# Last attention layer: projections from rounded parts, value sums in two PSUM banks; last expert's output tile by tile

## The diff under test

The rounded high part of the inputs and of the three weights is made on ScalarE, the low part (whole minus high) on VectorE, and queries, keys and values are each three products high x high, high x low, low x high. The bank of the value sums becomes two, and the ring of the other products goes from three banks to two. The addition of the output bias to h is split in two and goes between the softplus steps of the first chunk. The last expert's down product goes tile by tile. Some tensors move: `oT` and `recip` lie in a tensor that was free, and `decay` is freed earlier.

```diff
+        x_parts = sb("x_parts", [P, 2, 2, DK, CT], F32R)
+        w_parts = sb("qkv_parts", [P, 2, 3, DK, D], F32R)
...
-    made = ps[:, 6, 0:2 * R].rearrange("p (v r) -> p v r", v=2)
-    ring = [7] if softmax else [7, 4, 5]
+    MADE = 1 if softmax else 2
+    made = [ps[:, 6 - b, 0:2 * R].rearrange("p (v r) -> p v r", v=2) for b in range(MADE)]
+    ring = [7] if softmax else [7, 4]
...
+                elif layer > 0:
+                    if (name, m) == ("q", 0):
+                        done(pe, x_split, c + 1)
+                    if c == 0:
+                        done(pe, w_split, 1)
+                    for k in range(DK):
+                        last = product(nc, bank(job)[:, 0:CT], [w_parts[:, v, "qk".index(name), k, m * P:(m + 1) * P] for v in range(2)],
+                                       [x_parts[:, c % 2, v, k, :] for v in range(2)], k == 0, k == DK - 1)
...
-                            lhs, rhs = S.xT[:, k, c * CT + i * R:c * CT + (i + 1) * R], weight(core, "v3", DK)[:, k, :]
...
+                            last = product(nc, bank(job)[0:R, b * D:(b + 1) * D], [x_parts[:, c % 2, v, k, rows] for v in range(2)],
+                                           (w_parts[:, 0, 2, k, :], w_parts[:, 1, 2, k, :]), k == 0, k == DK - 1)
...
-                if u >= 1:
-                    done(pe, S.o_copied, u)
+                if u >= MADE:
+                    done(pe, S.o_copied, u - MADE + 1)
...
+            def x_lows(c):
+                done(dve, x_rounded, c + 1)
+                nc.vector.tensor_tensor(x_parts[:, c % 2, 1], S.xT[:, :, tokens(c)], x_parts[:, c % 2, 0].bitcast(F32),
+                                        ALU.subtract).then_inc(x_split.sem, 1)
...
+                w_lows(0, slice(0, 2))
+                x_lows(0)
+                w_lows(1, slice(2, 3))
...
-            nc.vector.tensor_tensor(S.h[:, :, :], S.h[:, :, :], row(core, f"o{layer}", R).unsqueeze(1).broadcast_to([R, IMAGES, D]),
-                                    ALU.add)
...
+                x_lows(1)
                 for step in range(3):
                     for n in (0, 1):
                         softplus(0, n, step)
+                    if step < 2:
+                        eight = slice(8 * step, 8 * step + 8)
+                        nc.vector.tensor_tensor(S.h[:, eight, :], S.h[:, eight, :],
+                                                row(core, "o3", R).unsqueeze(1).broadcast_to([R, 8, D]), ALU.add)
...
+                    if not softmax and at == 4 and c + 2 < CHUNKS:
+                        x_lows(c + 2)
...
+            def last_down(e):
...
+                for r in range(CR):
+                    cols = slice(r * P, (r + 1) * P)
+                    for k in range(HK):
+                        if r == 0 and k % 2 == 0:
+                            pe.wait_ge(S.hid_ready.sem, S.hid_ready.value(e, k // 2 + 1))
+                        last = product(nc, ps[:, 4 + r, 0:D], (hid[:, 0, k, cols], hid[:, 1, k, cols]),
+                                       (w2[:, 0, k, :], w2[:, 1, k, :]), k == 0, k == HK - 1)
+                    last.then_inc(S.out_ready.sem, 1)
```

More of the change, by code:

```diff
@@ L936, in image_attention @@
     weights = sb("weights", [R, WB, HALF, R])
-    recip = sb("recip", [P, R])
-    oT = sb("oT", [P, 2, DK, CT])
-    shifts = sb("move_shifts", [P, DK, QUAD])
     if softmax:
+        recip = sb("recip", [P, R])[:, :]
+        oT = sb("oT", [P, 2, DK, CT])
+        shifts = sb("move_shifts", [P, DK, QUAD])
         probs = sb("probs", [R, 2, HALF, R])
@@ L945, in image_attention @@
         soft = sb("soft", [P, 2, 4, DK, CT])
+        oT = S.yT[:, 0, :].rearrange("p (b k t) -> p b k t", b=2, k=DK)
+        recip = S.yT[:, 1, 0:R]
+        x_parts = sb("x_parts", [P, 2, 2, DK, CT], F32R)
+        w_parts = sb("qkv_parts", [P, 2, 3, DK, D], F32R)
+        whole_w = S.late[:, ATT["q3"][0] - FIRST:ATT["q3"][0] - FIRST + 3 * DK * D].rearrange("p (w k n) -> p w k n", w=3, k=DK)
     ps = S.ps
@@ L977, in image_attention @@
             S.scored, S.shifted, S.exponent, S.rows_turned, S.expanded, S.valued, S.o_copied, S.soft_ready, S.part_ready)
-    for s in used + tuple(S.bank_free):
+    x_rounded, x_split, w_rounded, w_split = S.moved, S.top_ready, S.all_ready, S.scale_ready
+    for s in used + (x_rounded, x_split, w_rounded, w_split) + tuple(S.bank_free):
         s.turns(0)
@@ L1039, in value_rows @@
                     done(pe, S.hidden_ready, c + 1)
+                elif c == 0:
+                    done(pe, w_split, 2)
                 at = LAT["v0"][0]
@@ L1042, in value_rows @@
                     i = 2 * half + b
[L1043 to L1046, removed]
-                            lhs, rhs = S.xT[:, k, c * CT + i * R:c * CT + (i + 1) * R], weight(core, "v3", DK)[:, k, :]
-                        last = nc.tensor.matmul(bank(job)[0:R, b * D:(b + 1) * D], lhs, rhs, start=k == 0,
-                                                stop=k == (0 if layer == 0 else DK - 1))
+                    rows = slice(i * R, (i + 1) * R)
+                    if layer == 0:
+                        last = nc.tensor.matmul(bank(job)[0:R, b * D:(b + 1) * D], latT[:, i * R:(i + 1) * R], S.lat[:, at:at + D],
+                                                start=True, stop=True)
+                    else:
+                        for k in range(DK):
+                            last = product(nc, bank(job)[0:R, b * D:(b + 1) * D], [x_parts[:, c % 2, v, k, rows] for v in range(2)],
+                                           (w_parts[:, 0, 2, k, :], w_parts[:, 1, 2, k, :]), k == 0, k == DK - 1)
                 last.then_inc(S.projected.sem, 1)
@@ L1087, in unit_values @@
                             lhs = (vals[:, c % 2, i, m * HALF // 2 + a], units_of)[v][:, 2 * odd:2 * odd + 2, :]
-                            last = nc.tensor.matmul(made[32 * a:32 * a + 32, v, :], lhs.rearrange("p c d -> p (c d)"),
+                            last = nc.tensor.matmul(made[u % MADE][32 * a:32 * a + 32, v, :], lhs.rearrange("p c d -> p (c d)"),
                                                     weights[:, u % WB, 2 * a + odd, :], start=odd == 0, stop=odd == 1)
@@ L1168, in unit_scale @@
                     done(dve, S.projected, number["out", 1, c - 2] + 1)
-                nc.vector.reciprocal(recip[:, :], made[:, 1, :])
+                nc.vector.reciprocal(recip, made[u % MADE][:, 1, :])
                 dve.drain()
-                nc.vector.tensor_tensor(oT[:, c % 2, m, image(u)], made[:, 0, :], recip[:, :], ALU.mult).then_inc(S.o_copied.sem, 1)
+                nc.vector.tensor_tensor(oT[:, c % 2, m, image(u)], made[u % MADE][:, 0, :], recip, ALU.mult).then_inc(S.o_copied.sem, 1)
                 dve.drain()
@@ L1192, in softplus, with w_lows @@
                         nc.vector.tensor_tensor(stat[:, c % 2], x, e, ALU.subtract).then_inc(S.queries_ready.sem, 1)
+            def x_lows(c):
+                done(dve, x_rounded, c + 1)
+                nc.vector.tensor_tensor(x_parts[:, c % 2, 1], S.xT[:, :, tokens(c)], x_parts[:, c % 2, 0].bitcast(F32),
+                                        ALU.subtract).then_inc(x_split.sem, 1)
+            def w_lows(n, which):
+                done(dve, w_rounded, n + 1)
+                nc.vector.tensor_tensor(w_parts[:, 1, which], whole_w[:, which], w_parts[:, 0, which].bitcast(F32),
+                                        ALU.subtract).then_inc(w_split.sem, 1)
             dve.wait_ge(S.weights_in.sem, 96)
@@ L1201, in _ @@
                 dve.sem_inc(S.pads_ready.sem, 1)
-            nc.vector.tensor_tensor(S.h[:, :, :], S.h[:, :, :], row(core, f"o{layer}", R).unsqueeze(1).broadcast_to([R, IMAGES, D]),
-                                    ALU.add)
-            if not softmax:
+            if softmax:
+                nc.vector.tensor_tensor(S.h[:, :, :], S.h[:, :, :], row(core, "o0", R).unsqueeze(1).broadcast_to([R, IMAGES, D]),
+                                        ALU.add)
+            else:
+                x_lows(1)
                 for step in range(3):
@@ L1300, in unit_turned, with x_highs, w_highs @@
                 act.sem_inc(S.expanded.sem, 1)
+            def x_highs(c):
+                if c >= 2:
+                    done(act, S.projected, number["v", 1, c - 2] + 1)
+                nc.scalar.activation(x_parts[:, c % 2, 0], S.xT[:, :, tokens(c)], ACT.Copy).then_inc(x_rounded.sem, 1)
+            def w_highs(which):
+                nc.scalar.activation(w_parts[:, 0, which], whole_w[:, which], ACT.Copy).then_inc(w_rounded.sem, 1)
             act.wait_ge(S.weights_in.sem, 96)
@@ L1305, in _ @@
                 done(act, S.pads_ready, 1)
+            else:
+                act.wait_ge(S.last_in.sem, 32)
+                w_highs(slice(0, 2))
+                x_highs(0)
+                w_highs(slice(2, 3))
+                x_highs(1)
             for job in head_jobs:
@@ L1326, in _ @@
                             widen(c + 1)
```

(19 more changed lines are left out.)

## What the kernel has to compute

```python
h = h + _L3_attn_ref(_layernorm(h), Wq, bq, Wk, bk, Wv, bv, Wo, bo)
# softplus(q), softplus(k), causal, 16 heads of 16; each sum is divided by its weights' sum
h = h + _L3_ffn_ref(_layernorm(h), w_router, w1, w2, bias)
# in it, for 8 experts of 384 rows each:
h = jax.nn.gelu(jnp.einsum('ech,ehf->ecf', xb, w1))
y = jnp.einsum('ecf,efh->ech', h, w2)
out = zeros.at[src].add(flat_w * yv)
```

## Where the time went without the edit

| | us |
|---|---|
| median of 3 runs | 1433.69 (1433.22 to 1433.94) |
| profiled execution, its own time | 1432.57 |
| span of the profile | 1430.5 |
| TensorE busy, whole span | 1062.5 |
| VectorE busy, whole span | 916.4 |
| chunk at 1112.2 to 1145.5 us: TensorE, VectorE, ScalarE busy | 30.49, 26.39, 12.82 of 33.30 |
| same chunk, mean granted TensorE clock | 0.84 |

### One profiled run, no edit

The page is one execution under the profiler, slowest core; times in us unless marked ns, Lnnn a source line. Parts: engine busy times, 40 slices in busy tenths (PEclk is TensorE's granted clock), DMA queues, the critical chain, the costliest instruction groups (busy, mean ns, idle before and its releaser), DMA issues. The chain is left out here.

```text
span 1430.5 us, 20887 instructions
## 1 busy us (share of the span) xinstructions
PE 1062.5 (74%) x7694; PEld 746.2 (52%) x7694; DVE 916.4 (64%) x1783; ACT 540.4 (38%) x928; POOL 193.0 (13%) x147
## 2 busy tenths in 40 slices
PE   6789873699178766602799999868966986369996
PEld 5445542466044336602545556658933544259996
DVE  4677675465546648877676556544577786767774
ACT  0554432133046644875324333343334330213331
POOL 0000000476110000000001011100000000026662
PEclk9799785799579976855799899869968898569998
DMA  6000007422400000000000000010000000335552
GB/s 211 1 2 1 1 2 301 154 80 78 91 1 1 2 1 1 0 0 0 17 0 1 1 0 1 1 59 25 0 1 1 2 1 1 103 125 159 146 145 45
DMA packets 21844, 63.12 MB, mean 44 GB/s; under 512 B 3816, under 2 KB 14151, under 8 KB 19024
## 3 DMA queue, kind: packets, MB, share of 16 engines
q1 hardware_dynamic: 13248, 44.35, 9.4%
q0 software_dynamic: 7584, 12.99, 3.9%
q10 hardware_dynamic: 912, 4.45, 0.9%
HBM read 51.24 MB, written 11.98 MB: 44 GB/s over the span
## 5 line engine op out<-in xcount | busy, mean ns | idle before, releaser
L1061 PE MATMUL ps<-wide,stat 64*96 64x384 f32 x256 | 69.3, 624 | 12.6 <-ACT wide L1287 10.0
L358 PE MATMUL ps<-con,xn 96*128 96x96 f32 x192 | 32.7, 370 | 57.9 <-DVE xn L427 57.9
L2780 POOL DMA_INDIRECT yT<-rows,row_source x24 | 41.9, 1745 | 248.2 <-DVEq L1985 199.7
L2711 ACT ACTIVATE gelu_out<-ps 128x768 f32<-128x768 f32 x32 | 26.1, 815 | 130.4 <-PE ps L273 120.8
L2949 PE MATMUL ps<-x_cut,down_parts 128*128 128x384 f32 x96 | 19.1, 365 | 74.5 <-DVE x_cut L3136 74.5
L278 ACT ACT_TABLE_LOAD x32 | 41.1, 1283 | 83.2 <-PEq L998 55.6
L600 PE MATMUL ps<-late_w,xT 128*96 128x512 f32 x128 | 62.0, 625 | 7.1 <-DVEq L682 7.1
L1169 DVE RECIPROCAL recip<-ps 128x96 f32<-128x96 f32 x64 | 48.1, 751 | 29.2 <-PE ps L1088 26.7
L2579 POOL DMA_INDIRECT xT<-rows,source x31 | 34.4, 1110 | 225.7 <-DVEq L2534 215.2
L358 PEld LDWEIGHTS ps<-con,xn 96*128 96x128 f32 x192 | 28.2, 204 | 63.1 <-DVE xn L427 55.4
L1088 PE MATMUL ps<-weights,vals 96*32 96x96 f32 x1024 | 38.6, 274 | 28.9 <-DVE oT L1171 28.8
(11 more groups left out here) (438 smaller groups left out, 2937.8 us busy)
## 6 DMA issues: line engine op xcount, KB each, us to landing
w_raw<-in_moe SPq DMA_DIRECT2D x16, 1024.0 KB, 5.4
expert_raw<-in_moe SPq DMA_DIRECT2D x8, 768.0 KB, 7.6
late_w<-in_att SPq DMA_DIRECT2D x1, 3072.0 KB, 27.1
rows_back<-made SPq DMA_DIRECT2D x8, 384.0 KB, 8.6
raw_w<-in_raw SPq DMA_DIRECT2D x1, 2304.0 KB, 16.8
expert_w<-in_moe SPq DMA_DIRECT2D x1, 2048.0 KB, 7.7
patches<-in_patches ACTq DMA_DIRECT2D x2, 768.0 KB, 8.9
patches<-in_patches SPq DMA_DIRECT2D x2, 768.0 KB, 17.5
```

Source lines behind the costliest of these rows:

```text
L358: last = nc.tensor.transpose(forth[i % RING][:, m, :], xn[:, i % XN, m * P:(m + 1) * P], ident[0:SEQ, 0:SEQ])
L1061: last = nc.tensor.matmul(scores[u % 2][0:R, b, :, :], stat[half, c % 2, m, image(u)], wide[half, c % 2, m, :, image(u)], start=True, stop ...
```

## Forecast, written ahead of the run

VectorE was taken to set the floor, near 29 us of a 33.3 us chunk in the last attention. Chunks and last units 6.5, less head 2, plus end 3, gave 7.5 us saved: 1426 us, range 1419 to 1431.5.

## Timing with the edit

About level: a run takes 0.44% less time than it did.

The changed kernel takes 1426.87 us, median of 20 runs, against 1433.03 us for 20 runs of the kernel before: ratio 0.9956, interval 0.994 to 0.9972, which is 4.0 to 8.6 us less. Single runs of either kernel lie up to 13 us apart. The profiled execution took 1424.98 us, with a span of 1423.0 us.

The account below looks back on a forecast made before the run.

Parts of the forecast that it names:

- the sum bank: Last attention: a second bank removes TensorE's wait for the division, up to 1.9 us per unit; next chunk's queries start earlier.
- the end: Last expert's down product and scatters: tile by tile only the last scatter is left after the last product, about 3 us saved.
- the chunks: Last attention, three chunks: 2.5 of VectorE's 4 us waiting goes, against an added subtraction and query wait; net 1.5 us each.
- the last units: Last eight units of the last attention: 0.25 us saved per unit.
- the head: Start of the last attention: first query waits about 2.5 us for roundings and subtractions; moved bias addition returns some; 2 us charged.
- Two ring banks: Last attention's chunks: with only two, the second query waits for the output rows' addition; counted within the net 1.5 us per chunk.
- The prediction's own case against it: Chunk borders and head: TensorE waits for additions, subtractions lengthen VectorE; costs 2 us per chunk, 3 at head; near 1437; slower 0.06.
- Products: Last attention's queries, keys, values: part products 0.17 us apart, two keys 2.1 us instead of 2.85; some 2 us TensorE per chunk.

## Afterwards

### Why the prediction came out right, and which of its steps did not

The time was forecast at 1426 us and measured at 1426.87. The direction was right, and so were two mechanisms, the sum bank and the end. The terms were not, and their errors cancel in part: of the 7.5 us forecast, the traces show 3.3 in the forecast's own terms (0.3 in the chunks, 4.0 in the last units, 1.8 at the end, less 2.8 at the head). That the time still came within 1 us is in good part luck.

The main cause of the gain is the second PSUM bank for the value sums. With a bank that otherwise lay unused it takes 4.6 us off the last attention (162.83 to 158.21), and the bank that the ring gives up for it costs 2.9 us (159.94 to 162.83). Put into the kernel before by itself, at that price, it takes 2.3 us off the last attention (159.73 to 157.48) and 3.1 us off the stretch from the start of the last attention to the end of the execution (375.26 to 372.14); the other 0.9 us fall behind the attention, in code that was not changed. The second cause is the last expert tile by tile, 1.7 us by itself (375.26 to 373.54). The cheaper products give nothing net (373.49 with products and new end but one sum bank and three ring banks, against 373.54 with the new end alone).

- **Chunks: 1.5 us saved in each of three, wrong.** The prediction held that VectorE waits about 4 us per chunk for TensorE and that 2.5 of them would go. Measured were +0.1, -1.5 and +1.1 us, 0.3 saved instead of 4.5. The failing step is that one chunk was taken for all: VectorE's waits for TensorE sum to 7.3, 4.0 and 0.4 us in the first three chunks before the change, and to 6.7, 1.9 and 1.9 us after it. The first chunk's waits are for the first scores and stay. At the border of the second, the one that was read, TensorE ran at a granted clock of 0.52, about its lower level: the output rows took 3.60 us there (3.59 and 3.31 us in two more executions of the same code), and 1.97 us at the next border, at a clock of 1.00. At that next border VectorE waited for nothing before the change, so there was nothing to win.
- **Two ring banks: priced too low.** That the second query would wait for the output rows' addition was foreseen, as part of the net. It is 1.2 us of waiting for the output rows' own bank and 1.9 us for the query's, and VectorE then idles 1.7 us. With three ring banks and one sum bank the third chunk takes 32.5 us, with two ring banks 34.4 to 34.7 us, whether there are one or two sum banks. The prediction's own case against it had 2 us per chunk for this and the added subtractions together, which was nearer: with one sum bank the third ring bank was worth 1.1 us in the second chunk and 2.2 us in the third.
- **Products: right in size, no gain in time.** Two keys take 2.31 us where 2.1 were forecast and 2.85 needed before. With one sum bank and three ring banks the products shorten two chunks by 2.4 and 0.8 us (in the first of the two the output rows took 1.97 us at a clock of 1.00 instead of 3.60 at 0.52, so part of this may be the clock's), and the head takes 2.8 us for the parts.
- **Head: 2 us, measured 2.8**, from the stage's start to the first mask. The first product starts 3.6 us after the stage does, instead of 0.2.
- **Last eight units: 2 us, measured 4.0.** Only the units were counted. The drain behind the last mask, where with one bank sums and divisions alternate and with two they do not, holds 2.7 us of it: from the last mask to the last addition 14.77 us before and 12.08 after.
- **End: 3 us, measured 1.8.** Two scatters of 1.87 us no longer stand ahead of the last one, 3.7 us. But the first tile has to wait for every hidden block, and the product ends 1.4 us later: its first and last records start 8.62 us apart before and 9.98 after. And before, the first tile was done six products before the last one, some 0.7 us. The wait was forecast at half a microsecond; the longest time from the start of one record to the start of the next is 1.09 us.

From the start of the last attention to the end the traces differ by 4.5 us (375.26 to 370.71): 1.5 in the attention, 1.8 at the end, and 1.2 in the unchanged router and experts between them. Of the 1.2 us, which the prediction put at nothing, 0.44 are four matmuls of the router at a granted clock near 1.00 instead of 0.50, as in every kernel traced with two sum banks and in none with one. 6.2 us lie between the medians, with an interval of 4.0 to 8.6. The traces' figure is inside. Whether the other 1.7 us are more than chance was not settled: the same code reached the last attention at 1050.5, 1052.2, 1055.2 and 1057.0 us in four executions.

### What to carry to other kernels

A wait that a trace shows at one turn of a loop has to be looked up at the next turn, with the granted clock beside it, before it is multiplied by the number of turns. A second buffer pays where two engines alternate with nothing else to do, here in the last units; where one of them is busy nearly without gaps it gave at most 0.3 us per chunk, and a buffer taken from another ring has a price there. The last attention's length repeated to 0.1 us in three executions of the same code (159.73, 159.68 and 159.75 us), a single chunk's to 0.3 us, so parts of a change can be priced by them where the whole time moves by several microseconds by itself. A stage behind the change can move with it although its code does not: here the router, by its clock.

### What the runs showed of the hardware

With the granted clock, the arrival at the last attention moved by microseconds. In one pair of executions of the same code it was 0.79 and 0.87 in the same 40 us of the first attention, with TensorE busy 35.4 and 33.3 us, and 2.9 us of distance arose there. A third execution was 1.6 us behind already at 34 us: from 17 to 36 us its clock was 0.91 instead of 1.00, and the same 72 matmuls were busy for 17.5 us instead of 15.8. No run set the clock, so that it is the cause is read from the traces, not tested.

The head shows a part product at both clocks. Timeline of the kernel after, TensorE, in the first queries and at the last keys of the head:

```profile
1057.00 0.52 PE L271 MATMUL ps<-x_parts,qkv_parts 128*128 128x384 f32 x1
1057.32 0.52 PE L272 MATMUL ps<-x_parts,qkv_parts 128*128 128x384 f32 x1
...
1062.07 0.34 PE L273 MATMUL ps<-x_parts,qkv_parts 128*128 128x384 f32 x1
1062.24 0.34 PE L271 MATMUL ps<-x_parts,qkv_parts 128*128 128x384 f32 x1
```

Starts are 0.32 us apart at a granted clock of 0.50 (1056.9 to 1057.7 us), that is 1.2 GHz, and 0.17 us at 1.00 (1062.0 to 1062.6 us), that is 2.4 GHz. The Trainium skill's page "TensorE: Matmul & The Clock Gate", section "Back-to-back issue gap", puts the isolated gap of a single matmul at its columns divided by 1.2 GHz while the clock is low, and by 2.4 GHz plus 2.5 ns once it is full. For 384 columns that is, as estimates from that page, 320 ns and 162.5 ns; the trace agrees with the first and is about 10 ns above the second.
